# Two transformer layers on eight cores: modulation in strips, a packed first load, and maxima added to the scores by a product

**Profile.** The page is one execution under the profiler, slowest core; times in us unless marked ns, Lnnn a source line. Parts: engine busy times, 40 slices in busy tenths (PEclk is TensorE's granted clock), DMA queues, the critical chain, the costliest instruction groups (busy, mean ns, idle before and its releaser), DMA issues.

```text
span 250.1 us, 4632 instructions; the slowest of 8 cores (247.3 to 250.1 us)
## 1 busy us (share of the span) xinstructions
PE 223.4 (89%) x1724; PEld 144.2 (58%) x1724; DVE 158.4 (63%) x328; ACT 112.1 (45%) x230; POOL 66.3 (27%) x137
## 2 busy tenths in 40 slices
PE   8599977996899899998998988977999999787995
PEld 3356432553445554556645867855777776454894
DVE  7512689788888669555184662239859884878620
ACT  2016205546576556664555105501826875334341
POOL 8404231105019401002700040402215450252210
PEclk9959999999999999999999999999999999999999
DMA  7874696052222100592000000720342100000000
GB/s 171 178 280 129 176 222 173 1 207 92 105 87 72 44 16 0 140 276 95 1 0 3 0 0 0 195 59 11 160 129 95 78 4 6 0 3 0 0 25 21
DMA packets 10684, 20.34 MB, mean 81 GB/s; under 512 B 1493, under 2 KB 8101, under 8 KB 9893
## 3 DMA queue, kind: packets, MB, share of 16 engines
q1 hardware_dynamic: 10661, 20.04, 27.2%
HBM read 14.12 MB, written 0.26 MB: 58 GB/s over the span
## 4 chain that ended last, share of the span: by engine, by line
PE 55%; DVE 16%; issue 11%; POOL 6%; DMA 5%; ACT 3%; SPq 3%; POOLq 0%; DVEq 0%; ACTq 0%
PE R L1027 13%; PE A L1027 12%; PE PB L1027 12%; PE OA L1027 11%; DVE nmax L772 6%; DMA const<-in_const 4%; PE MI L1027 3%; SPq L449 3%; POOL rstd L557 2%; DMA qst<-qpart 2%; PE MI L1217 1%; DVE stat L688 1%; DVE feat L748 1%; POOL w L598 1%; DVE tok L703 1%
## 5 line engine op out<-in xcount | busy, mean ns | idle before, releaser
L772 DVE TENSOR_REDUCE nmax<-R 128x1 f32<-128x512 f32 (+1 forms) x96 | 61.5, 684 | 9.7 <-PE R L1027 9.3
L975 ACT ACTIVATE ring<-A 128x512 f32<-128x512 f32 x96 | 52.0, 593 | 23.9 <-PE A L1027 21.4
L1027 PE MATMUL R<-kst,qst 128*128 128x512 bf16 (+1 forms) x128 | 31.9, 329 | 5.1 <-DVE nmax L772 3.3
L1027 PE MATMUL A<-qst,kst 128*128 128x256 bf16 (+1 forms) x256 | 30.4, 247 | 0.4
L1027 PE MATMUL OA<-ring,vaug 128*32 128x256 f32 (+1 forms) x512 | 29.2, 333 | 0.4 <-ACT ring L975 0.4
L1027 PEld LDWEIGHTS A<-qst,kst 128*128 128x128 bf16 x256 | 18.6, 98 | 11.8 <-ACT ring L975 4.1
L1027 PEld LDWEIGHTS R<-kst,qst 128*128 128x128 bf16 (+1 forms) x128 | 10.8, 98 | 20.9 <-DVE nmax L772 12.0
L608 POOL TENSOR_SCALAR mpart<-nmax 128x8 bf16<-128x8 f32 x16 | 3.2, 198 | 67.5 <-DVE nmax L772 53.5
L1027 PEld LDWEIGHTS OA<-ring,vaug 128*32 128x32 f32 x512 | 12.7, 108 | 8.8 <-issue 5.9
L1021 ACT ACTIVATE wide<-PB,cols 128x256 f32<-128x256 f32 (+1 forms) x16 | 6.7, 421 | 17.5 <-PE PB L1027 17.2
L1009 ACT ACTIVATE wide<-wide 128x512 f32<-128x512 f32 x12 | 7.6, 630 | 12.8 <-DVE wide L877 12.8
(11 more groups left out here) (188 smaller groups left out, 397.0 us busy)
## 6 DMA issues: line engine op xcount, KB each, us to landing
w<-in_w SPq DMA_DIRECT2D x4, 1024.0 KB, 6.7
kst<-kpart SPq DMA_DIRECT2D x24, 128.0 KB, 2.4
qst<-qpart SPq DMA_DIRECT2D x18, 128.0 KB, 2.6
ada_b<-in_ada_b SPq DMA_DIRECT2D x2, 1024.0 KB, 9.3
w_pqc<-in_pqc SPq DMA_DIRECT2D x2, 768.0 KB, 7.0
rowv<-in_rowv SPq DMA_DIRECT2D x2, 640.0 KB, 7.9
ada_a<-in_ada_a SPq DMA_DIRECT2D x2, 512.0 KB, 3.6
w_qk<-in_qk SPq DMA_DIRECT2D x2, 512.0 KB, 7.3
```

The lines of the kernel that those rows point to most:

```text
L772: e.tensor_reduce(to, r, AX.X, ALU.max, negate=True).then_inc(s_max, 1)
L975: e.activation(ring[:, m % RING, :], A[:, m % 2, :], ACT.Exp).then_inc(exp_done, 1)
L1027: return e.matmul(o, l, r, start=start, stop=stop, skip_group_check=True)
```

**Starting point.**

| | before |
|---|---|
| three timed runs | 252.21, 253.2, 268.3 us (median 253.2) |
| profiled execution, time | 251.86 us |
| its span on the slowest core (core 6) | 250.1 us |
| spans of the eight cores | 247.3 to 250.1 us |
| TensorE (PE) busy | 223.4 us (89%), 1724 products |
| VectorE (DVE) busy | 158.4 us (63%) |
| ScalarE (ACT) busy | 112.1 us (45%) |
| GpSimd (POOL) busy | 66.3 us (27%) |
| DMA | 20.34 MB, mean 81 GB/s |

**Task.**

```python
mod = silu(t_emb) @ ada_w + ada_b
shift_sa, scale_sa, gate_sa, shift_ff, scale_ff, gate_ff = split(mod, 6)
xm1 = ln(x) * (1 + scale_sa) + shift_sa
q, k, v = split_heads(xm1 @ qkv_w + qkv_b)
sa = softmax(q @ k.T * SCALE) @ v
x = x + gate_sa * (sa @ sa_proj_w + sa_proj_b)
qc = split_heads(ln(x) @ q_w + q_b)
kc, vc = split_heads(context @ kv_w + kv_b)      # layer 2: ln(context)
ca = softmax(masked(qc @ kc.T * SCALE)) @ vc
x = x + ca @ ca_proj_w + ca_proj_b
xm3 = ln(x) * (1 + scale_ff) + shift_ff
x = x + gate_ff * (gelu(xm3 @ fc1_w + fc1_b) @ fc2_w + fc2_b)
```

**Change tried.**

1. The first load holds the weights of the first modulation, the condition, the bias columns and the identity; the loads `cols`, `const` and `gates` are gone. `x` is laid out so that each partition reads one piece. The order of the loads is another.
2. Modulation: the condition, repeated to 32 columns, is the stationary operand, and the weights move in four strips, each into 32 partitions of the bank. VectorE copies the strips to `modrow` (with `mod_b` it adds the biases), TensorE transposes them into columns, and two products with a repeated column of the identity spread the gates.
3. From group 14 on (`DIRECT`), `scores` is a product of 96 rows, and a second product per head, with `pick` (three ones in a column) and `mrow`, adds the maxima. Their DMA to the stack falls away.
4. Each engine has its own list of steps (`SYNC_STEPS`, `POOL_STEPS`, `VECTOR_STEPS`, `SCALAR_STEPS`, `TENSOR_STEPS`), in place of one `STEPS`.

```diff
+DIRECT = GROUPS - NG1
+STRIPS = 4
+STRIP = P // STRIPS
...
-load mod_a 0, load x 0, warm 0, zero_q 0, warm 1, warm 2, warm 3, load x 1, warm 4, warm 5, warm 6, load cols 0,
-warm 7, warm 8, load gates 0, stat1 0, load const 0, warm 9, warm 10, warm 11, load qk 0, warm 12, warm 13, norm1 0,
-warm 14, stat1 1, warm 15, warm 16, load rows 0, prep 0, warm 17, warm 18, load v 0, norm1 1, warm 19, warm 20,
...
+SYNC_STEPS = """
+load mod_a 0, load x 0, load x 1, load v 0, load qk 0, load rows 0, load mod_b 0, load ones 0, k_parts 0, q_parts 0,
+k_parts 1, q_parts 1, load mod_a 1, max_row 0, load context 0, load kv 0, load rows 1, max_row 1, load v 1, load pqc 0,
...
+TENSOR_STEPS = """
+warm 0, warm 1, warm 2, warm 3, warm 4, mod_row 0, warm 5, warm 6, warm 7, warm 8, warm 9, warm 10, warm 11, turn1 0,
+warm 12, prep 0, warm 13, warm 14, warm 15, warm 16, warm 17, warm 18, turn1 1, warm 19, warm 20, warm 21, warm 22,
+k 0, q 0, mod_row 1, warm 23, warm 24, warm 25, warm 26, warm 27, warm 28, k 1, warm 29, v 0, q 1, rows 0 0, prep 1,
...
+        first = sb("first", [P, KC * 2 * D + KC + L * NCOL + P + HC])
...
+            e.memset(mrow.rearrange("p s n -> p (s n)").bitcast(F32), 0.0)
...
+            def mod_row(k):
+                n = MODS.index(k)
+                e.wait_ge(mod_full, n + 1)
+                if PREP[k][0] == "mod_a":
+                    ins = e.tensor_copy(modrow[:, 0:P], PB[:, 0, 0:P])
+                else:
+                    ins = e.tensor_tensor(modrow, PB[:, 0, 0:D], ada_b[:, 4 * KC * D:], ALU.add)
+                ins.then_inc(mod_ready, 1)
...
+                    e.tensor_copy(modc[:, i, 2, :], turned[:, :, 2, 0])
+                    e.tensor_scalar(modc[:, i, 3, :], turned[:, :, 3, 0], 1.0, None, ALU.add)
+                    ins = e.tensor_copy(gate[:, i], PB[:, 1, :].rearrange("p (g d) -> p g d", g=2))
...
+                    e.tensor_tensor(pick, pick, identb[:, 2 * n8:3 * n8], ALU.add).then_inc(consts, 1)
...
-            def prep(k):
+            def mod_row(k):
...
+                e.wait_ge(silu, 1)
+                e.wait_ge(ld_ada[2 * i + (what == "mod_b")], 16)
+                w = ada_a if what == "mod_a" else ada_b[:, 0:4 * KC * D].rearrange("p (k n) -> p k n", k=KC)
+                n = w.shape[2] // STRIPS
+                for q in range(KC):
+                    for j in range(STRIPS):
+                        ins = mm(PB[j * STRIP:(j + 1) * STRIP, 0, 0:n], silu_c[:, q:q + 1].broadcast_to([P, STRIP]),
+                                 w[:, q, j * n:(j + 1) * n], q == 0, q == KC - 1)
+                ins.then_inc(mod_full, 1)
+
+            def prep(k):
+                what, i = PREP[k]
                 if what == "mod_a" or what == "mod_b":
-                    e.wait_ge(silu, 1)
-                    w = ada_a if what == "mod_a" else ada_b
-                    e.wait_ge(ld_ada[2 * i + (what == "mod_b")], 16)
-                    for j in range(2 * KC):
-                        for q in range(KC):
-                            ins = mm(PB[:, 0, j:j + 1], w[:, q, j * P:(j + 1) * P], silu_c[:, q:q + 1], q == 0, q == KC - 1)
+                    e.wait_ge(mod_ready, MODS.index(k) + 1)
+                    if k == 0:
+                        e.wait_ge(ld_ada[0], 16)
+                    for c in range(1 if what == "mod_a" else KC):
+                        ins = e.transpose(PB[:, 0, D + c * P:D + (c + 1) * P], modrow[:, c * P:(c + 1) * P], ident)
                     if what == "mod_b":
-
-                        for q in range(KC):
-                            ins = mm(PB[:, 1, :], silu_c[:, q:q + 1].broadcast_to([P, P]), w[:, q, 2 * D:], q == 0, q == KC - 1)
+                        for j in range(2):
+                            ins = mm(PB[:, 1, j * D:(j + 1) * D], ident[:, j * STRIP:j * STRIP + 1].broadcast_to([P, P]), modrow)
...
+                if kc == 0 and g < DIRECT:
+                    e.wait_ge(mr_in[g % 2], 16 * (g // 2 + 1))
                 if kc == 0:
-                    e.wait_ge(mr_in[g % 2], 16 * (g // 2 + 1))
...
-                        ins = mm(A[:, m % 2, j * w:(j + 1) * w], keys_of(slice(0, P), h, g, k0, P),
-                                 queries_of(slice(0, P), h, g, queries(c)))
+                        deep = P if g < DIRECT else ROWS
+                        ins = mm(A[:, m % 2, j * w:(j + 1) * w], keys_of(slice(0, deep), h, g, k0, P),
+                                 queries_of(slice(0, deep), h, g, queries(c)), True, g < DIRECT)
+                        if g >= DIRECT:
+
+                            e.wait_ge(mr_ready, g + 1)
+                            ins = mm(A[:, m % 2, j * w:(j + 1) * w], pick[:, per * i + j:per * i + j + 1].broadcast_to([P, P]),
+                                     mrow[:, g % 2, 0:P], False, True)
```

More of the change, by code:

```diff
@@ L167 @@
[L167 to L206, removed]
@@ L207 @@
-"""
-def order():
-    steps = [step.split() for step in STEPS.split(",")]
-    return [tuple(int(w) if w.isdigit() else w for w in step) for step in steps]
-ORDER = order()
+MODS = [k for k, (what, _) in enumerate(PREP) if what in ("mod_a", "mod_b")]
+STRIPS = 4
[3 more added lines that the diff above has]
+k_parts 1, q_parts 1, load mod_a 1, max_row 0, load context 0, load kv 0, load rows 1, max_row 1, load v 1, load pqc 0,
@@ new lines @@
+max_row 2, load w1 0, max_row 3, load w2 0, load pqc 1, max_row 4, load mod_b 1, max_row 5, load qk 1, max_row 6,
+max_row 7, k_parts 2, q_parts 2, max_row 8, load kv 1, load w2 1, max_row 9, k_parts 3, max_row 10, max_row 11,
+load w1 1, max_row 12, max_row 13, fc2 2 0 3, fc2 3 0 3
+"""
+POOL_STEPS = """
+stat1 0, stat1 1, q_parts 0, q_parts 1, rows 0 3, rows 1 3, rows 2 3, rows 3 3, prep 4, rows 4 3, fold2 0 0, fold_p 0,
+rows 5 3, fold_b 0, add_p 0, rows 6 3, proj 0, norm2 0, rows 7 3, fold2 0 1, cross_proj 0, add_p 1, proj 1, norm2 1,
@@ new lines @@
+fold2 0 2, fold2 0 3, norm3 0, cross_proj 1, norm3 1, stat1 2, q_parts 2, rows 8 3, stat1 3, rows 9 3, rows 10 3,
+rows 11 3, rows 12 3, fold_b 1, rows 13 3, rows 14 3, fold2 1 0, factors 12, add_p 2, fold2 1 1, rows 15 3, factors 13,
+fold_p 1, proj 2, factors 14, factors 15, add_p 3, norm2 2, proj 3, norm2 3, fold2 1 2, fold2 1 3, cross_proj 2,
+norm3 2, cross_proj 3, norm3 3
+"""
+VECTOR_STEPS = """
+zero_q 0, mod_row 0, stat1 0, norm1 0, stat1 1, prep 0, norm1 1, turn1 0, turn1 1, k_parts 0, ident 0, k_parts 1, v 0,
@@ new lines @@
+mod_row 1, rows 0 0, rows 0 1, rows 0 2, rows 0 3, prep 1, v 1, rows 1 0, rows 1 1, rows 1 2, rows 1 3, rows 2 0,
+rows 2 1, rows 2 2, rows 2 3, rows 3 0, prep 2, rows 3 1, rows 3 2, rows 3 3, turn_u 0, mod_row 3, rows 4 0, prep 3,
+prep 4, rows 4 1, rows 4 2, rows 4 3, turn_u 1, rows 5 0, rows 5 1, rows 5 2, rows 5 3, rows 6 0, turn_u 2, rows 6 1,
+turn_u 3, rows 6 2, rows 6 3, proj 0, rows 7 0, norm2 0, rows 7 1, rows 7 2, rows 7 3, turn_u 4, cross_rows 0 0 0,
+cross_rows 0 0 1, cross_rows 0 1 0, cross_rows 0 1 1, cross_turn 0 0 1, cross_turn 0 1 1, cross_norm 0 0,
@@ new lines @@
+cross_norm 0 1, turn_u 5, cross_proj 0, turn_u 6, turn_u 7, norm3 0, turn3 0, proj 1, norm2 1, cross_rows 1 0 0,
+cross_rows 1 0 1, cross_rows 1 1 0, cross_rows 1 1 1, cross_turn 1 0 1, cross_turn 1 1 1, cross_norm 1 0,
+cross_norm 1 1, cross_proj 1, norm3 1, fc2 0 0 3, fc2 0 1 3, turn3 1, stat1 2, norm1 2, turn1 2, k_parts 2, fc2 1 0 3,
+rows 8 0, rows 8 1, fc2 1 1 3, rows 8 2, rows 8 3, stat1 3, rows 9 0, v 2, norm1 3, rows 9 1, rows 9 2, turn1 3,
+rows 9 3, rows 10 0, rows 10 1, rows 10 2, rows 10 3, k_parts 3, v 3, rows 11 0, rows 11 1, mod_row 5, rows 11 2,
@@ new lines @@
+rows 11 3, prep 5, turn_u 8, rows 12 0, rows 12 1, rows 12 2, rows 12 3, turn_u 9, rows 13 0, factors 12, rows 13 1,
+rows 13 2, rows 13 3, rows 14 0, turn_u 10, factors 13, rows 14 1, rows 14 2, rows 14 3, turn_u 11, rows 15 0,
+factors 14, rows 15 1, rows 15 2, rows 15 3, turn_u 12, prep 6, turn_u 13, factors 15, proj 2, norm2 2, turn_u 14,
+turn_u 15, cross_rows 2 0 0, cross_rows 2 0 1, proj 3, cross_turn 2 0 1, norm2 3, cross_norm 2 0, cross_norm 2 1,
+cross_rows 3 0 0, cross_rows 3 0 1, cross_proj 2, norm3 2, cross_turn 3 0 1, turn3 2, cross_norm 3 0, cross_norm 3 1,
@@ new lines @@
+cross_proj 3, norm3 3, turn3 3, fc2 2 0 3, fc2 3 0 3
+"""
+SCALAR_STEPS = """
+turn1 0, turn1 1, k 0, q 0, k 1, q 1, max_row 0, scores 0 0, scores 0 1, scores 0 2, max_row 1, scores 0 3, scores 1 0,
+take_u 0, max_row 2, scores 1 1, scores 1 2, scores 1 3, scores 2 0, take_u 1, max_row 3, scores 2 1, scores 2 2,
+scores 2 3, scores 3 0, scores 3 1, max_row 4, take_u 2, scores 3 2, scores 3 3, scores 4 0, scores 4 1, take_u 3,
+max_row 5, scores 4 2, turn_o 0, scores 4 3, scores 5 0, take_u 4, max_row 6, scores 5 1, turn2 0, scores 5 2,
@@ new lines @@
+cross_q 0, scores 5 3, scores 6 0, cross_rows 0 0 0, cross_rows 0 0 1, cross_rows 0 1 0, scores 6 1, cross_rows 0 1 1,
+cross_turn 0 0 0, scores 6 2, max_row 7, take_u 5, cross_turn 0 1 0, scores 6 3, scores 7 0, scores 7 1, take_u 6,
```

(85 more changed lines are left out.)

65 lines of the change are left out of this document (30 added, 35 removed).

**Predicted.** The prediction took TensorE, busy for 89% of the span, to bound the kernel where the chain of waits runs through it. First load, modulation, direct scores, then earlier scores and orders: 252.7 - 2 - 3 + 1.8 - 1 = 248.5 us, range 245.0 to 252.0.

**Outcome.** The kernel now needs 3.7% less time.

| | before | after |
|---|---|---|
| timed runs | 252.21, 253.2, 254.46, 268.3 us | 243.44, 243.67, 243.85, 244.9 us |
| median | 253.83 us | 243.76 us |
| profiled execution: slowest core | 250.1 us | 241.6 us |
| median of the eight cores | 248.4 us | 239.8 us |

The ratio is 0.963, with a 95% interval of 0.957 to 0.970: 3.7% faster, about 9.3 us. In some executions, whatever the kernel, the time is some per cent longer, mostly with the cores of one die at a lower granted clock; such executions, as the one of 268.3 us, are left out of every ratio and comparison here.

What follows compares the result with a forecast made beforehand.

Steps and rivals of the forecast that it cites:

- The engine orders: Separate step order per engine: with earlier scores, may give back 1 us.
- The modulation: Modulation blocks on TensorE by strips: 3 us counted off, as VectorE's maxima often pace layer 0 and VectorE gets an extra copy.
- a sum of 4.2: TensorE time saved in three modulation blocks, in layer 0, layer 1 and the last: 1.5 + 1.1 + 1.6 us.
- the three blocks that it priced: Second product of layer 0 (3.50 us), first of layer 1 (1.68), the last (3.59); new about 2, 0.6 for the small one.
- the row of sixteen records: Sixteen 128x128 f32 products in 32-column strips cost 0.59 us; eight of 256 columns should cost about the same.
- The first load: Kernel start: identity packed into the first load shrinks TensorE's 9.07 us wait until the next wait appears; 2 us off, an estimate.
- Direct scores: Last two groups get 32 more products on TensorE, 1.8 us more; earlier scores and separate engine orders may give back 1 us.

**Why the prediction was too small.**

It forecast 248.5 us, within 245 to 252; the kernel takes 243.8. The direction was right; of the gain, 9.3 us, it had 4.2. The main cause of the gain is the new order of work on the engines, which it priced at 1 us: with all orders put back and everything else of the change kept, the kernel took 255.5 us, where it takes 243.8 with them, and about 253 before the change.

- **The engine orders were priced at 1 us, as a refund for the direct scores.** With all five lists of steps in the old order, and strips, packed load and direct scores kept, the kernel took 255.5 us, 1.2% more than before and some 12 us more than with the new orders. With the new orders, packed load and direct scores but the old modulation, each block at the place of its strips, it took 249.8 us, 1.2% less than before; so without the strips the orders brought no more than 3.5 us, and packed load and direct scores are in that number. The two need each other: neither the orders without the strips nor the strips without the orders give 9.3 us. Part of it is seen directly. Two late stretches without any modulation, up to the second output transposes and up to the last transposes ahead of the MLP, shrank by 1.9 and 0.8 us with the new orders, in every kernel that had them, and by nothing in the two that had the old ones; between the second output transposes and the second input transposes of layer 1 it was about 1 us (0.9 to 1.3) against 0.2. In the first of them TensorE no longer waits 0.65 us for normalised rows, and its score products wait less for ScalarE's exponentials (1.2 in place of 2.1 us of their weight loads' time). The diff replaced one list by five; the forecast mentioned it, but looked up none of its effects.
- **The granted clock was not in the sum.** It is a second term that was put at nothing. In the kernel before, a core lost 3.7 us to the low clock in the mean of 80 core spans, in the kernel after 0.6 of 32. In the kernel before, cores with two falls of the clock were 1.7 us longer than cores with one, and each further fall added 1.9. So some 3.1 us of the 8.6 by which the mean core became shorter are clock, an estimate from these means. The clearest pair are two kernels with the new orders and the old modulation: where its blocks stood behind waits, the second took 6.3 us and the mean core lost 9.4 us to the clock; where they stood behind the key products, 3.5 and 1.2 us, and the kernels took 257 and 249.8 us. One core of the kernel before had no fall and still took 248.2 us, so the clock is not all that differs between cores. The profile of the kernel before showed the falls: mean clocks of 0.979 to 0.993 on seven of eight cores.
- **The modulation was priced by TensorE's busy time alone, 3 us after a sum of 4.2.** The sum was nearly right. From start to start on core 0, the three blocks that it priced take 2.1, 0.8 and 2.1 us, where they took 3.6, 1.7 and 3.6, and the first block, which it left out, 1.1 in place of 1.8: 10.7 us became 6.0. One reading in it was wrong without consequence: the row of sixteen records holds eight f32 products, as each f32 product leaves two records, so eight products of 256 columns took 1.0 us and not 0.59. In the new orders the strips brought 6.0 us (249.8 against 243.8 us; 4.8 in the mean core, 0.6 of it clock), so the cut from 4.2 to 3 us was not borne out. In the old orders they brought nothing: the kernel with strips was 1.2% slower than the one before, and the mean core without its clock as long (245.0 and 245.1 us). The strips need VectorE in the middle of a TensorE block; side by side, as the old order was given them, TensorE stood still for 3.2 us there.
- **VectorE's 2.5 us for the context's norm was missed.** It lies in the chain of waits of the kernel before, where two instructions of GpSimd held it up on four of eight cores. With GpSimd's scaling of weights moved behind it, and nothing else changed, it took 0.40 us and the kernel before became 1.3% faster (0.4% to 2.1%); at most 2.1 us of that can be the instruction. The kernel after has it at 0.40 us as well.
- **The first load: 2 us forecast, an estimate.** The wait for the identity is gone, as forecast. But the first key product starts only 1.0 us earlier (15.7 to 14.7 us in the median core), because the statistics and norms of `x` set the order behind it. The first score rows start 2.5 us earlier (30.0 to 27.5), and in that the second modulation block has a share. The term was about twice too large, and packing, loads' order and TensorE's order share what is left of it; packing by itself was not run.
- **Direct scores: 1.8 us of added products, forecast as a cost.** With the maxima of the last two groups by DMA again and the rest of the change kept, the kernel took 243.2 us, no measurable difference from 243.8; the stretch with the two groups was 0.6 us shorter. The term was too large.

So the terms that were too large (first load, the cost of the direct scores) nearly made up for each other, and what the sum lacked are the orders and the clock.

**What to carry to other kernels.**

When a diff moves the order of work as well as the work, price the order by itself: list, for each engine, which waits of the chain stand ahead of a step that moved. A step that splits one engine's block into two halves with another engine between them gave 6.0 us here with other work between the halves, and nothing with the halves side by side. And look at the granted clock of every core, and at the spans of the cores by their clock, before pricing a block: here two blocks behind waits of 1.8 and 4.6 us ran at the low clock and took nearly twice as long.

**What was not expected of the hardware.**

- Two instructions of 1.26 us on GpSimd, back to back, held up one instruction of VectorE for both: 2.49 us in place of 0.40. On another core (core 4 of the kernel with all orders old), with the same two instructions and the same 0.13 us between GpSimd's start and VectorE's, it took 1.27 us: it was done before the second had ended. What decides between the two is not shown. Where the weights landed about a microsecond later, VectorE was done before GpSimd began.
- The same block of 16 records of one-column products, f32, took 1.84 us at the full clock and 2.93 to 3.58 where the clock was low for most or all of it, and the 512-column products behind it (four records) 1.96 and 3.76.
- In the first microseconds the granted clock in the records is 1.00 although the products are slow: on core 0 of the kernel after, seven constant products of 512 columns take 3.17 us together at 7.5 us, and six take 1.46 at 12.3 us. On core 6 of the kernel before, five take 1.24 us at 10.0 us already. The mean clock of a core counts the falls, but not this slow beginning. The durations of equal products are the better witness.
